# Bias sum and row maximum of a head in one VectorE instruction with a second output, in place of two over four heads

### What does this kernel compute?

```python
x = hidden_states @ Wc + bc                       # 256 wide
q, k, v = proj(Wq, bq), proj(Wk, bk), proj(Wv, bv)  # 4 windows of T = 128 rows, 16 heads of 16
scores = einsum('bwhqd,bwhkd->bwhqk', q, k) * scale
scores = scores + rel_bias[rel]                   # one 128 x 128 table for all heads
probs = softmax(scores, axis=-1)
ctx = einsum('bwhqk,bwhkd->bwhqd', probs, v)
```

### What does the change do?

`row_max` and the semaphore `max_ready` go, and so do all calls of `row_max` (64 at run time). `add_bias` becomes four instructions, one for each head of 128 x 128: each reads the head's scores from `bank_a[0]` and the bias table, writes the negated sum into `s_sb`, and has a second output, the minimum of that negated sum along the row, which is the negated row maximum, into `neg_max`. The last of the four frees the bank. `probs` waits for `a_free[0]` instead, and its exponential has `scale=-1.0` to undo the sign. The calls of `add_bias` stay where they were in the hand-written order, and nothing else on any queue moves.

```diff
+BIG = 3.0e38
-        max_ready = sem("max_ready")
             def probs(b, w, g):
-                act.wait_ge(max_ready, GROUPS * (b * TT + w) + g + 1)
+                act.wait_ge(a_free[0], A_BATCH * b + A_PROJ + GROUPS * w + g + 2)
                 for j in range(HG):
                     last = nc.scalar.activation(s_sb[:, g % 2, j], s_sb[:, g % 2, j], ACT.Exp,
-                                                bias=neg_max[:, g % 2, j:j + 1])
+                                                bias=neg_max[:, g % 2, j:j + 1], scale=-1.0)
                 last.then_inc(exp_done, 1)
                 dve.wait_ge(a_full[1], k0 - 1)
-                nc.vector.tensor_tensor(s_sb[:, g % 2], bank_a[0][:].rearrange("p (h n) -> p h n", h=HG),
-                                        bias[:].unsqueeze(1).to_broadcast([P, HG, P]), ALU.add)\
-                    .then_inc(a_free[0], 1)
-
-            def row_max(b, w, g):
-                dve.wait_ge(a_free[0], A_BATCH * b + A_PROJ + GROUPS * w + g + 2)
-                nc.vector.tensor_reduce(neg_max[:, g % 2], s_sb[:, g % 2], AX.X, ALU.max, negate=True)\
-                    .then_inc(max_ready, 1)
+                for j in range(HG):
+                    last = nc.vector.tensor_tensor_reduce(
+                        out=s_sb[:, g % 2, j], in0=bank_a[0][:, j * P:(j + 1) * P], in1=bias[:], scale=-1.0, scalar=BIG,
+                        op0=ALU.add, op1=ALU.min, accum_out=neg_max[:, g % 2, j:j + 1])
+                last.then_inc(a_free[0], 1)
```

More of the change, by code:

```diff
@@ L1692, in opening @@
                 add_bias(0, 0, 0)
-                row_max(0, 0, 0)
                 gather(0, 0, 0)
@@ L1696, in opening @@
                 add_bias(0, 0, 1)
-                row_max(0, 0, 1)
                 scan(0, 1, 0)
@@ L1704, in opening @@
                 gather(0, 1, 0)
-                row_max(0, 0, 2)
                 add_bias(0, 0, 3)
                 scan(0, 2, 0)
-                row_max(0, 0, 3)
                 gather(0, 1, 1)
@@ L1720, in opening @@
                 weights_T(0, 3, 0)
-                row_max(0, 1, 0)
                 gather(0, 2, 1)
@@ L1750, in tile_first @@
                 gather(0, 4 * w, 3)
-                row_max(0, w, 3)
                 weights_T(w, 0, 2)
@@ L1761, in tile_first @@
                 gather(0, 4 * w + 1, 3)
-                row_max(0, w + 1, 0)
                 weights_T(w, 1, 2)
@@ L1786, in first_seam @@
                 gather(0, 11, 3)
-                row_max(0, 3, 1)
                 add_bias(0, 3, 2)
                 residual1(0, 2)
-                row_max(0, 3, 2)
                 scan(0, 13, 0)
@@ L1793, in first_seam @@
                 add_bias(0, 3, 3)
-                row_max(0, 3, 3)
                 gather(0, 12, 1)
@@ L1872, in first_seam @@
                 add_bias(1, 0, 0)
-                row_max(1, 0, 0)
                 skip_in(1, 3)
@@ L1878, in first_seam @@
                 add_bias(1, 0, 1)
-                row_max(1, 0, 1)
                 product(row(1, 0), 1)
@@ L1886, in first_seam @@
                 add_bias(1, 0, 3)
-                row_max(1, 0, 2)
                 gather(1, 0, 2)
@@ L1895, in first_seam @@
                 gather(1, 1, 1)
-                row_max(1, 0, 3)
                 low(row(1, 0), 2)
@@ L1903, in tile @@
                 add_bias(b, w, 0)
-                row_max(b, w, 0)
                 gather(b, 4 * w - 2, 0)
@@ L1915, in tile @@
                 low(row(b, w - 1), 3)
-                row_max(b, w, 1)
                 scan(b, 4 * w, 0)
@@ L1928, in tile @@
                 add_bias(b, w, 3)
-                row_max(b, w, 2)
                 product(row(b, w), 1)
@@ L1941, in tile @@
                 product(row(b, w), 2)
-                row_max(b, w, 3)
                 scan(b, 4 * w + 2, 0)
@@ L1960, in seam @@
                 gather(b, 10, 2)
-                row_max(b, 3, 0)
                 low(row(b, 2), 3)
                 quantised_T(row(b, 3))
-                row_max(b, 3, 1)
                 gather(b, 10, 3)
@@ L1971, in seam @@
                 scan(b, 12, 1)
-                row_max(b, 3, 2)
                 gather(b, 11, 2)
@@ L1983, in seam @@
                 gather(b, 12, 3)
-                row_max(b, 3, 3)
                 product(row(b, 3), 1)
@@ L2060, in seam @@
                 quantise(row(b + 1, 1), b, 1)
-                row_max(b + 1, 0, 0)
                 add_bias(b + 1, 0, 1)
@@ L2068, in seam @@
                 add_bias(b + 1, 0, 2)
-                row_max(b + 1, 0, 1)
                 low(row(b + 1, 0), 1)
-                row_max(b + 1, 0, 2)
                 gather(b + 1, 0, 1)
@@ L2079, in seam @@
                 gather(b + 1, 1, 0)
-                row_max(b + 1, 0, 3)
                 low(row(b + 1, 0), 2)
@@ L2090, in ending @@
                 scan(B - 1, 11, 0)
-                row_max(B - 1, 3, 0)
                 gather(B - 1, 10, 1)
@@ L2103, in ending @@
                 gather(B - 1, 11, 1)
-                row_max(B - 1, 3, 1)
                 add_bias(B - 1, 3, 2)
@@ L2114, in ending @@
                 gather(B - 1, 12, 1)
-                row_max(B - 1, 3, 2)
                 statistics3(row(B - 1, 2))
@@ L2123, in ending @@
                 add_bias(B - 1, 3, 3)
-                row_max(B - 1, 3, 3)
                 low(row(B - 1, 3), 1)
```

2 lines of the change are left out of this document (removed).

### What did one profiled run look like?

How to read it: one execution, slowest core, us unless ns; L and a number is a source line. 1 busy time by engine, 2 the same in 40 slices (tenths; PEclk the granted TensorE clock), 3 DMA queues, 4 the chain that set the end, 5 groups by cost and what they waited for, 6 DMA issues and landing times.

```text
span 973.6 us, 12713 instructions
## 1 busy us (share of the span) xinstructions
PE 846.4 (87%) x4258; PEld 531.9 (55%) x4258; DVE 851.6 (87%) x1168; ACT 683.4 (70%) x1148; POOL 442.8 (45%) x260
## 2 busy tenths in 40 slices
PE   5978888788988898999899898999899898885997
PEld 3357676574455565655456565555456565562453
DVE  1499999999799999999879999999879999987554
ACT  3876565656797787876878887876878887773531
POOL 2055554551356665553345565553345565453000
PEclk9996757779989989999979989999979989978999
DMA  7213242310100021000001021000001011100000
GB/s 226 78 33 108 76 152 98 112 54 19 45 23 33 22 76 33 33 1 28 30 21 45 22 76 34 32 1 35 5 18 44 23 33 34 33 11 0 11 22 23
DMA packets 29216, 43.93 MB, mean 45 GB/s; under 512 B 6128, under 2 KB 10096, under 8 KB 29152
## 3 DMA queue, kind: packets, MB, share of 16 engines
q1 hardware_dynamic: 26512, 42.52, 13.8%
q10 hardware_dynamic: 2640, 0.59, 0.3%
HBM read 38.78 MB, written 4.33 MB: 44 GB/s over the span
## 4 chain that ended last, share of the span: by engine, by line
DVE 50%; PE 27%; issue 14%; ACT 6%; POOL 1%; DMA 1%; ACTq 0%; DVEq 0%; POOLq 0%
DVE h L1519 18%; DVE acc L1536 12%; PE bank_f L2421 3%; PE bank_a L2275 3%; PE bank_m L2397 3%; DVE s_pT L1402 3%; DVE neg_max L1408 3%; PE bank_a L2302 2%; PE bank_f L2498 2%; DVE p_lo L1600 2%; DVE g_p L1596 2%; DVE h L1451 2%; PE bank_a L2320 2%; PE bank_m L2361 2%; DVE st L1422 1%
## 5 line engine op out<-in xcount | busy, mean ns | idle before, releaser
L524 POOL TENSOR_TENSOR b_x<-u,b_row 128x1024 f32<-128x1024 f32 x124 | 340.2, 2753 | 271.2 <-DVE h L1519 270.0
L1519 DVE TENSOR_TENSOR_SCAN h<-d_a,b_x 128x1024 f32<-128x1024 f32 x128 | 292.3, 2300 | 0.0
L2397 PE MATMUL bank_m<-ident,h 128*128 128x128 f32 x1024 | 176.3, 308 | 41.9 <-DVE acc L1536 35.5
L1536 DVE SCALAR_TENSOR_TENSOR acc<-bank_m,c_cols,acc 128x512 f32<-128x512 f32 x256 | 186.3, 740 | 7.9 <-PE bank_m L2397 6.7
L893 ACT ACTIVATE d_a<-delta,a_neg 128x511 f32<-128x511 f32 x256 | 168.8, 712 | 26.7 <-DVE h L1519 26.3
L2397 PEld LDWEIGHTS bank_m<-ident,h 128*128 128x128 f32 x1024 | 132.5, 159 | 85.1 <-DVE acc L1536 39.6
L814 ACT ACTIVATE s_pT<-s_pT,neg_max 128x128 f32<-128x128 f32 x256 | 81.5, 390 | 13.2 <-DVE neg_max L1408 12.7
L936 ACT ACT_TABLE_LOAD x46 | 59.0, 1283 | 44.7 <-PE bank_f L2421 44.4
L512 POOL TENSOR_TENSOR rs<-ve,neg_half 128x1 f32<-128x1 f32 (+1 forms) x36 | 28.9, 803 | 130.7 <-DVE neg_mean L1617 70.1
L2302 PE MATMUL bank_a<-k_par,qT 32*128 32x256 f32 x256 | 84.4, 455 | 1.7 <-ACT v_aug L808 1.1
L2320 PEld LDWEIGHTS bank_a<-v_aug,s_pT 128*128 128x128 f32 x512 | 73.1, 219 | 9.6 <-issue 6.8
(11 more groups left out here) (182 smaller groups left out, 1459.0 us busy)
## 6 DMA issues: line engine op xcount, KB each, us to landing
b_row<-bc_rows SPq DMA_DIRECT2D x64, 256.0 KB, 3.2
x_next<-in_x_dram SPq DMA_DIRECT2D x4, 1024.0 KB, 5.9
y<-in_L_ffn_W_g_dram SPq DMA_DIRECT2D x16, 256.0 KB, 2.6
xn<-in_L_ffn_W_u_dram SPq DMA_DIRECT2D x16, 256.0 KB, 3.0
g_p<-in_L_ffn_W_d_dram SPq DMA_DIRECT2D x16, 256.0 KB, 2.9
out_dram<-y SPq DMA_DIRECT2D x16, 256.0 KB, 2.0
cx<-in_ctx_dram SPq DMA_DIRECT2D x4, 512.0 KB, 5.0
acc<-n_L_xattn_in_proj_w_dram ACTq DMA_DIRECT2D x1, 512.0 KB, 5.9
```

Source lines behind the costliest of these rows:

```text
L524: nc.gpsimd.tensor_tensor(b_x[:, half], du[:, halves(half)], b_row[:, n % 2].unsqueeze(1).to_broadcast([P, EH, S]), ALU.mult)\
L1519: nc.vector.tensor_tensor_scan(flat(h[:, (n + 1) % 2, halves(half)]), flat(d_a[:, half]), flat(b_x[:, half]), 0.0, ALU.mult, ALU.add).then ...
L1536: nc.vector.scalar_tensor_tensor(acc[:, i], bank_m[bank][:], c_cols[:, i, bass.ds(n, 1)], acc[:, i], ALU.mult, ALU.add).then_inc(m_free[ba ...
L2397: last = tr(bank_m[bank][:, c * P:(c + 1) * P], h[:, (n + 1) % 2, c, i * P:(i + 1) * P], ident[:])
```

### How fast was the old version?

| | |
|---|---|
| median of 3 runs | 966.23 us (965.66 to 974.34) |
| the profiled execution | 975.33 us, of which span from first to last instruction 973.6 us |
| DVE busy | 851.6 us, 87% of the span, 1168 instructions |
| PE busy | 846.4 us, 87% |
| ACT busy | 683.4 us, 70% |
| POOL busy | 442.8 us, 45% |
| the bias sums (line 1402) | 64, 43.7 us, mean 683 ns |
| the row maxima (line 1408) | 64, 43.4 us, mean 678 ns |
| the exponentials (line 814) | 256, 81.5 us, mean 390 ns |

### What happened to the run time?

The edit saved 0.56% of the run time.

| | before | after |
|---|---|---|
| median, 20 runs each | 967.42 us | 963.96 us |
| ratio, 95% interval | | 0.9944 (0.9919 to 0.997) |
| the profiled execution | 975.33 us | 961.53 us |
| DVE busy | 851.6 us | 834.3 us |
| step of a group's bias sum and maximum on DVE | 1.22 us | 0.84 us |

A forecast was written before the change was run, and what follows sets the result against it. DVE's summed instructions were taken as the bound outside the seams. 78.1 us removed, 71.7 added: 6.4 less, times 0.84 gives 5.4 us, so a median of 960.8 us, range 946 to 991.

The forecast's parts named there:

- The bound: Between 65 and 865 us, outside the seams, the sum of DVE's instructions sets the end; DVE 97 to 99% busy.
- The removed part: 64 bias sums, 64 row maxima and 12 waits leave DVE's queue: 78.1 us, 1.22 us a group.
- The main part: 256 instructions over 128 elements on DVE, a step of 0.21 us each: 53.8 us added.
- The second output: Writing each head's 128 x 1 minimum on DVE adds 0.07 us, making a head 0.28 us.
- The hidden second output: Rival: the second write on DVE costs nothing, head 0.21 us, 24.3 us less DVE work, 945.8 us; chance 0.17.
- The part that reaches the end: Share of DVE's saving that shortens the kernel: 54 groups at 0.9, 10 at 0.5, factor 0.84; 5.4 us.
- The bank held longer: Rival: `bank_a[0]` freed after 1.1 to 1.2 us instead of 0.7 delays PE; at most a few us, 966.
- ACT's earlier start: ACT's exponentials can start earlier, `neg_max` being there 1.1 us after the sum begins; at most 1 us in the seams.

The follow-up runs named there:

- the filler: Changed kernel with a reduction over 300 constant elements, result unused, at each of the 64 places of the row maximum; ratio 1.0023 to the kernel before.
- half_pool_before: Kernel before with GpSimd's 123 large multiplies (line 524) over half of their elements, apart from one at the start; ratio 1.0001.

### Why was the prediction right, and where it was not?

The forecast was 5.4 us less; 5.4 us less was measured. That is two errors that cancelled, 24.3 us at 0.22 in place of 6.4 at 0.84, so the size was luck.

- *The bound.* Right as to what an added microsecond does: 11.5 us of load gave 11.5 us (7 to 16). Wrong as to a saved one. I read 97 to 99% on DVE and few waits as proof that only the sum of DVE's instructions counts. But the length of an instruction can hide a wait, and a scan's did; and the few waits stay few only as long as VectorE is late. In a stretch of 140 us they went from 1.3 to 4.7 us once it was faster.
- *The removed part.* 78.1 us by the steps; the filler that restored it restored the time.
- *The main part.* 0.21 us a head from the sizes 512 and 256: measured 0.21.
- *The second output.* The term that was mis-sized: 0.07 us expected, in the middle between 0 and 0.18; measured 0 as a step, 0.015 against a built-in sum. The hidden second output, the rival to which I gave 0.17, is what happened. My reason for it was that no row excluded it, and I preferred the nearest rows, own instructions of 128 x 1. It is such an instruction here too, with a record of 82 ns; only its start coincides with the next one's. By the Trainium skill's rule of two instructions without a hold ("VectorE: DVE Perf Modes", section "Two Vector instructions with no wait between them") the count of 512 was right, and the trace agrees. The step of its own that I drew from it for the second instruction is not in the trace, and the page gives no price for it.
- *The part that reaches the end.* The other failed step: 0.84 expected, 0.22 measured. With the right head of 0.21 my sum would have given 945.8 us, and the ratio would have missed by 1.6%. I looked for the next bound among the shares of busy time, PE at 86 to 90%, and left out GpSimd, which has 45%. Its multiplies and the scans exclude each other: 2.28 + 2.36 = 4.64 us a pair, and a batch has up to 32 pairs, an estimated 148 us of 218.5 even if neither disturbs the other. Nor did I count that ACT, with 17 to 39% free, would be late for VectorE after a small step of GpSimd. What part the granted clock had in the 0.22 is open.
- *The bank held longer.* PE's waits for line 1403 in after are 8.1 us of weight loads and 1.5 us of matmuls, more than the 5 us that I allowed and up from the earlier trace rows; the filler run shows that it costs the time nothing clear.
- *ACT's earlier start.* Its wait for `neg_max` fell from 12.7 to 2.5 us, and no run sets apart what that was worth.

### What carries over to other kernels?

Where an engine looks full, measure a filler and a removal before believing that its busy time is the price: here a microsecond added cost about one, and a microsecond saved gave a fifth. Look for records longer than the shortest of their kind and lay them beside the other engine that has two operands in SBUF; a wait of that sort stands in no list of waits. Look as well for small instructions of that other engine that fall behind a long one, and follow who waits for them. Where two kernels differ in their mean granted clock, price that difference before you give a cause the rest. The reduction that rides on the elementwise instruction cost next to nothing here (0.015 us over 128 elements), even though it forced four instructions in place of one.

### What did the runs show of the hardware?

- The accumulator read behind a VectorE instruction has a record of 76 to 91 ns in after and a step of 0.00 us (median of 256): the next instruction starts with it.
- A scan and a GpSimd multiply, each with two float32 operands in SBUF, exclude each other: 2.28 us became up to 3.35, and 2.36 became 4.27; a scan that was held ends 2.15 us after the multiply, 19 times of 19 in after. GpSimd instructions over 128 x 1 are held too, 2.60 us in place of 0.55.
- The time of a seam goes with the granted clock of TensorE, 72.2 us at 1.00 (half_pool_before), 74.6 at 0.95, 78.3 at 0.89, 80.9 at 0.82, with 282 to 290 matmuls in each, but not by it alone, since 0.93 came with 76.5 to 78.6; two profiles of one kernel had it at 0.95 and at 0.82 in the same place.
